# Three reorderings in a fused attention and LoRA kernel: the first step's key rotation, the last step's transposes, and two low-part splits

### What does this kernel compute?

```python
x = x + attention(x, Wq, Wk, Wv, Wo, ...)     # softmax(rope(norm(q)) . rope(norm(k))) v, then Wo
x = x + block1(x)                             # x W^T + (x A^T) B^T * 0.5
x = x + block2(x)                             # x W^T + 2 * sum over the top 2 experts
x = x + block3(x)                             # down(silu(gate(x)) * up(x)), each with LoRA
```

### Which lines change?

Three lists get another order; no instruction is added or dropped, apart from the waits that `block1(0)` does not repeat for its second part.

In the first step VectorE rotates row 1's key before it normalises P's third head and before it rotates row 1's query. In the last step TensorE transposes P's second head between the third and the fourth chunk of `block1(0)`, and the pieces of the output projection are cut at 4 instead of 2 and 10; VectorE makes the low part of `b1_rows` two places later. GpSimd makes the low part of the router's weights `ra_pair` after the four pieces of `w2_pair` instead of ahead of them.

```diff
@@ -636,10 +636,10 @@
             a1_split(0)
             a1_split(1)
             v_low(NT - 1, 1)
+            for c in range(DC):
+                w2_low(c)
             pool.wait_ge(ra_hi, 1)
             pool.tensor_tensor(ra_pair[:, 1], ra_raw[:], ra_pair[:, 0].bitcast(F32), ALU.subtract).then_inc(ra_lo, 1)
-            for c in range(DC):
-                w2_low(c)
             a1_split(2)
             pool.wait_ge(b2_hi, 1)
             pool.tensor_tensor(b2_pair[:, 1], b2_raw[:], b2_pair[:, 0].bitcast(F32), ALU.subtract).then_inc(b2_lo, 1)
@@ -1117,19 +1117,16 @@
                     make_tabs(n + 1)
                 if w:
                     w_high(n + PIECES, par)
-                if not first:
-                    mask_min(n, par, 2)
-                else:
+                if first:
+                    k_rope(n + 1, 1 - par)
                     normalise(n, 2)
-                if first:
                     q_rotate(n + 1)
-                else:
-                    q_times_cos(n + 1)
-                if first:
                     pt_low(n, 0)
                     mask_min(n, par, 3)
-                k_rope(n + 1, 1 - par)
-                if not first:
+                else:
+                    mask_min(n, par, 2)
+                    q_times_cos(n + 1)
+                    k_rope(n + 1, 1 - par)
                     normalise(n, 2)
                 if not first:
                     o_low(n - 1)
@@ -1226,11 +1223,11 @@
                 normalise(n, 2)
                 o_low(n - 1)
                 pt_low(n, 0)
+                mask_min(n, par, 3)
+                pt_low(n, 1)
                 dve.wait_ge(b1_hi, 1)
                 rows = slice(R1, 2 * R1)
                 dve.tensor_tensor(b1_rows[rows], b1_raw[rows], b1_rows[rows].bitcast(F32), ALU.subtract).then_inc(b1_lo, 1)
-                mask_min(n, par, 3)
-                pt_low(n, 1)
                 normalise(n, 3)
                 pt_low(n, 2)
                 add_attention(n - 1)
@@ -1538,13 +1535,13 @@
                                          start=(c, j) == (0, 0), stop=(c, j) == (DC - 1, 0))
                 last.then_inc(low_done, 1)
 
-            def block1(b):
-                if b == 0:
+            def block1(b, chunks=range(DC)):
+                if b == 0 and chunks[0] == 0:
                     pe.wait_ge(low_lo, 1)
                     pe.wait_ge(w1_lo, DC)
                 if b == 1:
                     pe.wait_ge(x2_done, 1)
-                linear(y1_ps, x1t_pair, w1_pair, range(DC), False)
+                linear(y1_ps, x1t_pair, w1_pair, chunks, False)
 
             def block1_lora(b):
                 pe.wait_ge(low_lo, b + 1)
@@ -1593,12 +1590,12 @@
                 lora1(0)
                 transpose_p(n, 0)
                 scores(n, 3)
-                block1(0)
-                project_out(n - 1, 0, 2)
+                block1(0, range(0, DC - 1))
                 transpose_p(n, 1)
-                project_out(n - 1, 2, 10)
+                block1(0, range(DC - 1, DC))
+                project_out(n - 1, 0, 4)
                 transpose_p(n, 2)
-                project_out(n - 1, 10, 12)
+                project_out(n - 1, 4, 12)
                 block1_lora(0)
                 x1_transpose(1)
                 transpose_p(n, 3)
```

### Where does the old version spend its time?

One profiled execution on the slowest core, in us unless ns is written; L12 is line 12 of the kernel. 1 busy time (PEld: TensorE's weight loads), 2 busy tenths in 40 slices (PEclk: granted clock), 3 DMA queues, 4 the chain that ended last, 5 costly groups with the idle time before them and its releaser, 6 DMA issues.

```text
span 1406.3 us, 26951 instructions
## 1 busy us (share of the span) xinstructions
PE 1392.4 (99%) x8035; PEld 1205.6 (86%) x8035; DVE 1096.9 (78%) x2220; ACT 853.2 (61%) x2092; POOL 802.9 (57%) x799
## 2 busy tenths in 40 slices
PE   7999999999999999999999999999999999999999
PEld 5888888888888888888888888888888888888887
DVE  7888888888888888888888888888888666654543
ACT  6777666666666666666666666666676423433332
POOL 6655555555555666666666666666566331444442
PEclk9999999999999999999999999999999999999999
DMA  5533333333333232322222223222232540343341
GB/s 189 162 110 106 109 106 102 102 104 102 102 103 108 70 78 69 72 65 65 67 66 67 66 66 80 66 71 47 81 90 69 148 105 24 103 138 110 113 124 69
DMA packets 191440, 129.87 MB, mean 92 GB/s; under 512 B 118832, under 2 KB 158384, under 8 KB 188864
## 3 DMA queue, kind: packets, MB, share of 16 engines
q1 hardware_dynamic: 190592, 126.97, 32.8%
q0 software_dynamic: 416, 1.11, 0.3%
q10 hardware_dynamic: 288, 0.07, 0.0%
HBM read 125.25 MB, written 24.64 MB: 107 GB/s over the span
## 4 chain that ended last, share of the span: by engine, by line
PE 80%; SPq 14%; issue 3%; DVE 1%; DMA 1%; POOL 1%; ACT 0%
PE banks L328 19%; PE banks L329 19%; PE banks L330 19%; PE banks L1454 10%; PE banks L1428 8%; SPq L348 7%; SPq L341 3%; SPq L401 3%; PE banks L1390 1%; PE banks L1685 1%; PE banks L1699 1%; PE banks L1512 1%; PE banks L1638 1%; SPq L375 1%; PE banks L1537 0%
## 5 line engine op out<-in xcount | busy, mean ns | idle before, releaser
L750 ACT ACTIVATE prob<-prob,nbias 128x640 f32<-128x640 f32 x256 | 210.3, 822 | 142.4 <-DVE nbias L1032 142.4
L1003 DVE TENSOR_TENSOR pt_pair<-banks,pt_pair 128x640 fp32r<-128x640 f32 x256 | 211.0, 824 | 103.9 <-ACT pt_pair L746 101.5
L1032 DVE CUSTOM_DVE_ANT_0 prob<-banks,mask,q_rs 128x640 f32<-128x640 f32 x256 | 220.1, 878 | 37.2 <-PE banks L330 37.2
L1454 PE MATMUL banks<-w_pair,o_pair 128*128 128x512 f32 x768 | 224.3, 414 | 0.0
L746 ACT ACTIVATE pt_pair<-banks 128x640 fp32r<-128x640 f32 x256 | 179.3, 700 | 40.7 <-PE banks L1428 40.7
L1428 PE MATMUL banks<-ident,prob 128*128 128x128 f32 x1280 | 185.2, 276 | 0.8 <-DVE pt_pair L1003 0.7
L1428 PEld LDWEIGHTS banks<-ident,prob 128*128 128x128 f32 x1280 | 147.5, 141 | 43.0 <-issue 30.9
L328 PE MATMUL banks<-w_pair,x_pair 128*128 128x256 f32 (+1 forms) x512 | 177.9, 347 | 0.2 <-DVE w_pair L1080 0.2
L329 PE MATMUL banks<-w_pair,x_pair 128*128 128x256 f32 (+1 forms) x512 | 172.7, 337 | 0.0
L330 PE MATMUL banks<-w_pair,x_pair 128*128 128x256 f32 (+1 forms) x512 | 172.1, 336 | 0.0
L328 PE MATMUL banks<-kt_pair,qt_pair 128*128 128x320 f32 x512 | 163.8, 320 | 0.7 <-DVE kt_pair L1003 0.7
(11 more groups left out here) (196 smaller groups left out, 3440.8 us busy)
## 6 DMA issues: line engine op xcount, KB each, us to landing
w_raw<-in_w_att SPq DMA_DIRECT2D x56, 320.0 KB, 3.1
w_raw<-in_fw SPq DMA_DIRECT2D x66, 256.0 KB, 3.2
x_raw<-in_xT SPq DMA_DIRECT2D x64, 256.0 KB, 3.2
kt_all<-in_kT SPq DMA_DIRECT2D x128, 128.0 KB, 2.5
kv_raw<-in_kv SPq DMA_DIRECT2D x384, 32.0 KB, 1.6
kt_raw<-kt_all SPq DMA_DIRECT2D x38, 256.0 KB, 3.0
kv_raw<-in_kv SPq DMA_DIRECT2D x608, 16.0 KB, 1.5
fb_all<-in_gu_b SPq DMA_DIRECT2D x32, 176.0 KB
```

Of the source, the lines that this page charges most:

```text
L750: act.activation(prob[:, h, :], prob[:, h, :], ACT.Exp, bias=nbias[:, h:h + 1], scale=-1.0, accum_out=psum_row[:, h:h + 1]).then_inc(exped, 1)
L1003: dve.tensor_tensor(pair[1], src, pair[0].bitcast(F32), ALU.subtract).then_inc(lo_sem, 1)
L1032: dve.tensor_tensor_reduce(out=prob[:, h, :].rearrange("p (a n) -> p a n", a=2), in0=score_ps[h % 2][:, :, 0:HALF], in1=mask[:, n % B, :]. ...
L1454: last = pe.matmul(misc_ps, o_pair[:, j, h, :], w_pair[:, k, ds(at + h * HID, HID)], start=i == 0, stop=i == 3 * REP - 1)
```

### How long did it take before?

| | before |
|---|---|
| median of 3 runs | 1408.1 us (1407.76 to 1408.95) |
| the profiled execution: its time, its span | 1408.14 us, 1406.3 us |
| mean granted TensorE clock | 0.997 |
| busy: TensorE (PE) | 1392.4 us, 99% of the span |
| busy: VectorE (DVE) | 1096.9 us, 78% |
| busy: ScalarE (ACT) | 853.2 us, 61% |
| busy: GpSimd (POOL) | 802.9 us, 57% |

### Did it help?

About level: a run takes 0.18% less time than it did.

| | before | after |
|---|---|---|
| median | 1408.34 us (1406.67 to 1410.66, 20 runs) | 1405.89 us (1404.08 to 1408.86, 20 runs) |
| ratio of the two | | 0.9982, 95% interval 0.9976 to 0.9988 |
| the profiled execution: its time, its span | 1408.14 us, 1406.3 us | 1408.86 us, 1407.0 us |
| mean granted TensorE clock | 0.997 | 1.00 |

The change makes the kernel faster by 0.18%, 2.45 us between the medians. The profiled execution of the kernel after is the slowest of its 20, slower than the profiled one of before. So the two traces show where time is won and lost, and the medians say how much.

What follows compares the result with a forecast made beforehand. The prediction took TensorE, busy for 99% of the span, to bound the kernel. It added 4.2 us (first step) and 0.4 us (last step) to about 4.6, took 4.5, and forecast 1403.6 us, range 1402.3 to 1405.6.

Steps and rivals of the forecast that it cites:

- The wait for row 1's key goes, and the slow clock with it: First step: TensorE's 3.75 us wait for row 1's rotated key goes, with about 2.5 us lost to a lower clock.
- 0.6 us comes back at the query, and 4.2 us are left: First step: VectorE reaches the query's rotation 0.6 us later, leaving a gain of about 4.2 us.
- 6.2: First step: wait for row 1's key and slow clock together cost TensorE some 6.2 us.
- The last step gives 0.4 us: Last step: taking b1's split off VectorE's chain and transposing P's second head earlier gives about 0.4 us.
- The router's later split: Last step: the router's weights come later, but still about 1.5 us before TensorE asks for them.
- Everything behind is bound by TensorE, so the gain lasts: Steps behind the first: TensorE sets their time, so the gain of about 4.6 us should last.
- The chance of 0.02 for slower: Whole kernel: a chance of 0.02 that the change makes it slower by over 0.2%.

### Why was the prediction wrong?

**The main cause.** The change won 4.7 us of TensorE's time in the first step, and SyncE's load queue took much of it back: all of it in the profiled execution, and by the medians more than half, since 2.45 us less the 0.55 us of the last step leaves 1.9 us. In the early steps the queue, and not TensorE, sets the time, until 275 us in the profiled execution before and until 362 us in the one after. TensorE's own step is 17.15 us long (row 17's query is copied 17.15 us after row 16's in the kernel before); the page loads of successive rows start 17.46 us apart before (from 52.66 to 401.89 us over 20 rows) and 17.55 us apart after. That queue starts from GpSimd's low part of row 0's values, which ran at 28.94 us before and at 28.83 us after, so the queue stood where it was while TensorE moved ahead. TensorE then waited 3.3 us behind the load of x and 3.4 us for pages in the profiled execution. The test is a pair of kernels in which the queue was relieved, with the load of x split and the key copies of a step made as one issue of the same bytes from fixed pages: there the change was worth 3.9 us (1402.44 us with it, 1406.34 us without), against 2.45 us with the queue as it is. The waits and the chain are shown; the 1.45 us between the two gains rest on 5 and 10 runs of that pair.

The steps of the prediction, one by one:

- *The wait for row 1's key goes, and the slow clock with it.* Right. The wait of 3.75 us is gone, and the granted clock is 1.00 from 28 to 36.3 us, where it was 0.77 on the mean and then 0.50. In windows of half a microsecond the clock before is 1.00 until 30.0 us, 0.69 in the next window, 0.50 from 30.5 to 37.0, 0.98 in the one after that and 1.00 from 37.5 on, so the fall comes in the idle 3.75 us and lasts behind it. After, every such window from 26 to 41 us has 1.00, with holes of 0.90 and 1.08 us in the stretch.
- *0.6 us comes back at the query, and 4.2 us are left.* Right in kind, and too low. The hole at the query grew from 0.58 to 0.90 us, so 0.3 us came back there. From 6.2 less 0.6 to 4.2 is a further term of 1.4 us, which was the author's estimate and which no run shows; what the trace after shows in its place is a new hole of 1.08 us ahead of a transpose of P. Row 2's query is copied out 4.7 us earlier than before, when the difference that stood already at row 1 (0.43 us) is taken off.
- *The last step gives 0.4 us.* Right: 0.55 us in the trace, and 0.52 us in the trace of a kernel with the last step's part alone. The router's later split cost nothing: its low part was ready at 1110.99 us, 1.94 us before TensorE's first product with it (the prediction expected 1.5), and TensorE has no wait for it.
- *Everything behind is bound by TensorE, so the gain lasts.* This is the step that failed. It was read from TensorE's busy share of 99%. The profile's page of the kernel before had the answer further down: SyncE's queue with 14% of the chain that ended last, some 200 us in which the queue, and not TensorE, set the time. In those steps TensorE can run ahead of the queue only until it waits for the next load, and by row 16 (286 us) it had: in the profiled execution with the first step's part alone, row 16's query is copied 0.2 us later than before, and nothing of the 4.7 us is left.
- *The chance of 0.02 for slower.* No fall of the clock and no wait for the router showed in the trace after; the danger that mattered, the queue, is not in the prediction.

How the queue's step is filled is plain in its timeline after: 16 issues of pages, 6 of key copies, two loads, and then a gap in which the chain has the two reads for the next page numbers (L341, 1.60 and 1.67 us).

```profile
68.85 9.02 SPq L348 DMA_DIRECT2D kv_raw<-in_kv  x16
78.05 4.01 SPq L401 DMA_DIRECT2D kt_all<-in_kT  x6
82.11 0.57 SPq L375 DMA_DIRECT2D w_raw<-in_w_att  x1
82.73 0.44 SPq L372 DMA_DIRECT2D x_raw<-in_xT  x1
```

9.02 + 4.01 + 0.57 + 0.44 + 1.60 + 1.67 is 17.3 us, above TensorE's 17.15 us before the small gaps are counted; with them the next row's loads start at 86.84 us, 17.99 us behind these. What fills the queue is the issuing and not the moving of data: 14.0 of the 17.3 us are issues, while the DMA engines were busy for 0.37 of the stretch from 60 to 280 us and the queue waited for nobody. The issues of pages follow each other 0.5 us apart and a page lands in 1.6 us, so one issue is the smaller part, but the sixteen of a step add up to some 9 us of the queue, and that sum is what decides.

**What stays open.** The time won of 2.45 us is more than the last step's 0.5 us and what the two profiled executions leave of the first step. The page loads of a row took 7.9 to 9.9 us to issue, differently from row to row and from execution to execution. Where they are issued quicker, more of the first step's gain may come through; no run here shows that. How the 2.45 us divide was not settled: with the first step's part alone the ratio was 0.9994 (0.9984 to 1.0003), and with the last step's part alone 0.9994 (0.9985 to 1.0002), neither clear of noise. With the load of x split and the key copies in one issue, the kernel with the change took 1402.44 us and the one without it 1406.34 us, a difference of 3.9 us, where the traces of the two promise some 4.8 us (4.97 us at row 2, 0.7 us of them lost between rows 3 and 4, and 0.53 us in the last step); the changed one of the pair started 1.7 us late in its profiled execution, and five runs do not tell whether that is usual.

### What carries over to other kernels?

Before a hole on a nearly full engine is priced as a gain, look at which chain the steps behind it are on: a share of a DMA-issuing queue in the chain that ended last, 14% here, marked steps in which 4.7 us won on TensorE turned into waits of 3.3 us for x and 3.4 us for pages. Compare the period of the queue's loads with the period of the compute engine's steps (17.46 us against 17.15 us before); if the queue's is longer, give the queue fewer issues first (with the load of x split in both, one issue for five or six key copies, from fixed pages, took the changed kernel from 1407.4 to 1402.4 us), and move compute afterwards. Starting the queue earlier is the other way; no run here tried it.

### What did the runs show of the hardware?

- The key's rotation was shorter with GpSimd idle. Before, its second product took 1.61 us and the next subtraction 1.17 us while GpSimd ran subtractions of 1.57 and 1.31 us; after, with GpSimd idle, they took 0.34 and 0.23 us. The split of b1 fell from 1.63 us, beside two such subtractions, to 0.68 us, with GpSimd idle for the first 0.51 us of it. The product of 1.61 us ended 0.14 us behind the GpSimd subtraction that ran beside it, and the subtraction of 1.17 us 0.08 us behind the next one. What holds the one up beside the other no run here shows.
- While the 2 MB of x were loading, SyncE's two reads for the next page loads (L341: a pointer, then the page numbers) took 3.59 and 3.20 us in the chain after, against 1.54 and 1.68 us a step later. Together they took 6.7 to 7.2 us at this place in each of the eight traces, and 3.2 to 3.3 us by their medians over a kernel. That it is the load of x that slows them was not tested by itself.
- What an issue cost the queue grew far less than what it moved: a page of 16 or 32 KB took 0.32 us of the queue, a key copy of 128 KB 0.49 us, the copies of a step in one issue of 640 KB or more 0.52 us, and the 2 MB of x 0.57 us.
